# Diagonals of mean and rstd in bf16, broadcast with bf16 ones

## The edit

`dg` becomes a bf16 view of the first 256 fp32 columns of the same buffer, the identity that VectorE multiplies into it is the bf16 one, and the all-ones matrix is the bf16 one that the kernel has for other sums. The fp32 ones leave the constants, which shrink from 288 to 160 columns.

```diff
-    d_cf = nc.dram_tensor("cf", [128, 288], F32, kind="ExternalInput").ap()
+    d_cf = nc.dram_tensor("cf", [128, 160], F32, kind="ExternalInput").ap()
...
-    ones_f = cf[:, 128:256]
-    bias = cf[:, 256:288]
+    bias = cf[:, 128:160]
...
-    dg = xres[2]
+    dg = xres[2][:, 0:256].bitcast(BF16)
...
         def bcast_mean(t):
             eng.wait_ge(fin_d, NF * t + 8)
-            eng.matmul(misc[:], ones_f, dg[:], start=True, stop=True).then_inc(bc_mm, 1)
+            eng.matmul(misc[:], ones_b, dg, start=True, stop=True).then_inc(bc_mm, 1)
 
         def bcast_rstd(t):
             eng.wait_ge(fin_d, NF * t + 11)
-            eng.matmul(misc[:], ones_f, dg[:], start=True, stop=True).then_inc(bc_mm, 1)
+            eng.matmul(misc[:], ones_b, dg, start=True, stop=True).then_inc(bc_mm, 1)
...
-            eng.tensor_tensor(dg3, rows(ident_f, 128), over(nm[:], 128), ALU.mult
+            eng.tensor_tensor(dg3, rows(ident_b, 128), over(nm[:], 128), ALU.mult
                               ).then_inc(fin_d, 1)
...
-            eng.tensor_tensor(dg3, rows(ident_f, 128), over(rv[:], 128), ALU.mult
+            eng.tensor_tensor(dg3, rows(ident_b, 128), over(rv[:], 128), ALU.mult
                               ).then_inc(fin_d, 1)
```

More of the change, by code:

```diff
@@ L123, in build_program @@
     sb = E(nc.sbuf_tensor("sb", [128, TB], F32))
-    cf = E(nc.sbuf_tensor("cf_sb", [128, 288], F32))
+    cf = E(nc.sbuf_tensor("cf_sb", [128, 160], F32))
     cb = E(nc.sbuf_tensor("cb_sb", [128, 512], BF16))
@@ L699, in vector_program @@
         one = lambda a: a.rearrange("p (c one) -> p c one", one=1)
-        dg3 = dg[:].rearrange("p (c w) -> p c w", w=128)
+        dg3 = dg.rearrange("p (c w) -> p c w", w=128)
         def fin_stat(t):
@@ L1200 @@
     rows = np.arange(128)
-    cf = np.zeros((128, 288), np.float32)
+    cf = np.zeros((128, 160), np.float32)
     cf[:, 0:128] = np.eye(128)
-    cf[:, 128:256] = 1
-    cf[:, 256:288] = bbase.reshape(NN, 128).T
+    cf[:, 128:160] = bbase.reshape(NN, 128).T
     cb = np.zeros((128, 512), BF)
```

## What the kernel has to compute

```python
m = jnp.mean(x, -1); v = jnp.var(x, -1)
xn = (x - m) / jnp.sqrt(v + 1e-5)
s = einsum('bsk,nk->bsn', xn, weight * elem_mask)
y = einsum('bth,oh->bto', xn, W_base) + b_base
z = einsum('bth,erh->bter', xn, lora_A[active])
alpha = softmax(log(prior + 1e-12) + xn @ router_W.T + router_b)   # of the active experts
y = y + einsum('bteo,bte->bto', einsum('bter,eor->bteo', z, B) * 2.0, alpha)
out = x + s * silu(y)
```

## Baseline

| | us |
|---|---|
| time, median of 3 (lowest to highest) | 1925.31 (1924.82 to 1926.16) |
| span of the profiled execution, slowest core | 1928.5 |
| spans of its 8 cores | 1921.0 to 1928.5 |
| TensorE busy | 1864.9 (97%) |
| VectorE busy | 1326.6 (69%) |
| ScalarE busy | 293.3 (15%) |
| GpSimd busy | 392.9 (20%) |
| chain that ended last | PE 88%, DMA 6%, DVE 3% |

### Its profile

How to read it: one execution, slowest core, us unless ns; L and a number is a source line. 1 busy time by engine, 2 the same in 40 slices (tenths; PEclk the granted TensorE clock), 3 DMA queues, 4 the chain that set the end, 5 groups by cost and what they waited for, 6 DMA issues and landing times.

```text
span 1928.5 us, 27435 instructions; the slowest of 8 cores (1921.0 to 1928.5 us)
## 1 busy us (share of the span) xinstructions
PE 1864.9 (97%) x8716; PEld 843.1 (44%) x8716; DVE 1326.6 (69%) x2174; ACT 293.3 (15%) x332; POOL 392.9 (20%) x347
## 2 busy tenths in 40 slices
PE   3798999999999999999999999999999999999998
PEld 1343444444444444444444444444444444444443
DVE  3678778676677667666776766676677667667664
ACT  0565101111111111111111111111111111111110
POOL 3222112111112111111221111122111112211111
PEclk8899999999999999999999999999999999999999
DMA  9995465566655556565555656555555655556651
GB/s 148 154 184 118 112 204 156 161 164 153 162 143 141 130 158 164 153 161 147 140 129 156 163 154 157 152 131 140 154 163 155 155 151 134 139 153 163 154 153 33
DMA packets 103390, 286.54 MB, mean 149 GB/s; under 512 B 11728, under 2 KB 11984, under 8 KB 103248
## 3 DMA queue, kind: packets, MB, share of 16 engines
q1 hardware_dynamic: 53712, 195.32, 39.3%
q10 hardware_dynamic: 37440, 67.45, 12.2%
q0 software_dynamic: 12096, 22.03, 7.8%
HBM read 273.21 MB, written 33.55 MB: 159 GB/s over the span
## 4 chain that ended last, share of the span: by engine, by line
PE 88%; DMA 6%; DVE 3%; issue 1%; DVEq 0%; ACT 0%; POOLq 0%; ACTq 0%; SPq 0%
PE pb L431 43%; PE pb L444 41%; DMA xn<-xa 5%; PE pb L401 1%; PE pb L357 1%; DMA wbuf<-wbp 1%; DMA ring<-wp 1%; DVE gbuf L678 1%; DVE sb L585 0%; DVE pooled L635 0%; PE pb L366 0%; DVE sb L794 0%; DVE sb L588 0%; DVE gbuf L799 0%; DVE gbuf L781 0%
## 5 line engine op out<-in xcount | busy, mean ns | idle before, releaser
L431 PE MATMUL pb<-xn,wbuf 128*128 128x512 bf16 x4096 | 894.7, 380 | 4.1 <-DVE wbuf L663 4.1
L444 PE MATMUL pb<-xn,wbuf 128*128 128x512 bf16 x3712 | 821.7, 379 | 0.0
L431 PEld LDWEIGHTS pb<-xn,wbuf 128*128 128x128 bf16 x4096 | 398.8, 98 | 483.0 <-issue 10.1
L444 PEld LDWEIGHTS pb<-xn,wbuf 128*128 128x128 bf16 x3712 | 361.2, 98 | 432.3 <-issue 2.2
L1102 POOL TENSOR_TENSOR xres<-xres,gbuf 128x512 f32<-128x512 f32 x128 | 190.9, 1491 | 776.8 <-DVE gbuf L799 764.9
L585 DVE TENSOR_TENSOR sb<-wbuf 128x512 f32<-128x512 bf16 x256 | 232.4, 908 | 169.5 <-ACT wbuf L1003 112.9
L1096 POOL TENSOR_TENSOR gbuf<-gbuf,rbc 128x512 f32<-128x512 f32 x128 | 154.0, 1206 | 645.9 <-ACT gbuf L1025 645.9
L1025 ACT ACTIVATE gbuf<-gbuf,cf_sb 128x512 f32<-128x512 f32 x128 | 92.3, 722 | 873.0 <-DVE gbuf L785 810.7
L1003 ACT CAST wbuf<-ring 128x1024 bf16<-128x1024 f32 x116 | 120.8, 1041 | 614.1 <-issue 535.3
L588 DVE TENSOR_TENSOR sb<-sb 128x256 f32<-128x256 f32 x256 | 159.2, 622 | 28.1 <-DVE sb L585 1.9
L663 DVE TENSOR_TENSOR wbuf<-ring,texp 128x1024 bf16<-128x1024 f32 x128 | 160.1, 1253 | 4.8 <-DMA ring<-wp 4.2
(11 more groups left out here) (104 smaller groups left out, 452.0 us busy)
## 6 DMA issues: line engine op xcount, KB each, us to landing
ring<-mkp SPq DMA_DIRECT2D x128, 512.0 KB, 5.7
ring<-wp SPq DMA_DIRECT2D x128, 512.0 KB, 6.0
ring<-wbp SPq DMA_DIRECT2D x116, 512.0 KB, 5.2
xres<-xa ACTq DMA_DIRECT2D x128, 256.0 KB, 4.4
out<-xres ACTq DMA_DIRECT2D x128, 256.0 KB, 3.1
xn<-xa POOLq DMA_DIRECT2D x64, 256.0 KB, 9.7
wbuf<-wbp POOLq DMA_DIRECT2D x12, 256.0 KB, 10.2
gbuf<-ap_ POOLq DMA_DIRECT2D x4, 256.0 KB, 9.7
```

The source lines that it names most:

```text
L431: mm = eng.matmul(pb[g % 6][:], w[:, kc * 128:(kc + 1) * 128], xq(t, kc), start=kc == 0, stop=kc == NK - 1)
L444: eng.matmul(pb[g % 6][:], w[:, kc * 128:(kc + 1) * 128], xq(t, kc), start=kc == 0, stop=False)
```

## Measured

Run time stayed within half a per cent, down by 0.17%.

Over 20 runs each the kernel took 1923.26 us (median) after the change and 1926.07 us before it. The ratio is 0.9983, with a 95% interval of 0.9976 to 0.9989: 3.3 us less, between 2.1 and 4.6 us. Some runs are slow because one die is granted a lower clock; the ratios leave them out, and so do the medians of the experiments. The profiled execution's span was 1919.7 us, where that of before was 1928.5 us. That part is scatter of the first loads, and what follows counts from the transposes of block 0.

The account below looks back on a forecast made before the run. The prediction took TensorE to be full over the whole kernel but the startup to end on the loads of x, issued until 158.0 us. Savings of 1.4 + 1.3 = 2.7 us gave 1922.6 us, range 1918.5 to 1926.0.

Parts of the forecast that it names:

- The price of a broadcast: Each of eight broadcasts: fp32 0.86 us to the next work, bf16 0.22, so 0.64 us saved; VectorE's diagonal keeps its duration.
- Blocks 0 and 1 and the mean of block 2 bring nothing, since the loads set the time: Startup before 160 us: loads fix the stall's start, so TensorE arrives earlier and idles longer; these five broadcasts save nothing.
- The rstd broadcast of block 2 saves 1.4 us behind the idle time: Block 2, after TensorE's 4.77 us idle time: at half clock, 1.84 us to the next start becomes about 0.45.
- Block 3 saves 1.3 us: Block 3's two broadcasts, between the first matmuls of s, save 0.64 us each, 1.3 us together.
- Its own rival: Startup: the five broadcasts of blocks 0 and 1 and block 2's mean count too, so 5 to 6 us come off.
- The way to the other side: Before 168.74 us TensorE's idle time grows about 2 us, half clock behind it lasts several us longer: 1929.5 us.

## Review

### Why the total was right and the way to it was not

**The main cause.** The change takes 0.64 us of TensorE time per broadcast (0.86 to 0.22 us to the next matmul). In the startup stages of blocks 0 and 1 and in that of block 3 TensorE is what everything waits for, so there the gain arrives. With bf16 in blocks 0 and 1 alone, the time from the transposes of block 0 to those of block 1 fell from 32.12 to 30.83 us, exactly two broadcasts, and 3.2 us (2.7 without one core whose VectorE never stalled) were gone by the time the last block's LoRA rows began. With bf16 in blocks 2 and 3 alone 1.5 us were gone there, and with all eight 4.6, so the parts add up. With the whole change 4.5 us are gone between the first transposes and the end (1836.6 to 1832.1 us, means of the cores), and 3.3 us (2.1 to 4.6) in the timed runs.

**The price of a broadcast.** The forecast took 0.86 us for an fp32 broadcast and 0.22 for a bf16 one, and it said that VectorE's diagonals would stay. Both hold: 0.22 us after, and 682 and 693 ns for the diagonals, before 682 and 692. The broadcast right behind the long idle time went from 1.84 us at half clock to 0.38 (164.40 to 164.78), about the 1.4 us less that the forecast named.

**"Blocks 0 and 1 and the mean of block 2 bring nothing, since the loads set the time."** This step failed. The prediction took the last load, issued at 158 us, for a bound on TensorE. But TensorE reaches the data of that load some 28 us later: on the same core the last six matmuls of `y` that read it start at 185.96 us. In the trace of before it doesn't wait for a load once between 85 and 240 us on any core, and from the transposes of block 0 to those of block 2 it had 0.2 us of idle time per block. By the forecast's own terms five broadcasts of 0.64 us would have made the idle time behind them 3.2 us longer (it said about 2); it grew by 0.5 us, from 4.39 to 4.86 in the mean of the cores. With the two blocks in bf16 alone 2.4 us were gone at the transposes of block 2, and the idle time behind did not grow (4.26 us, 4.09 before).

What misled is the VectorE stall of 7 us. Its start is indeed set by the loads: GpSimd begins its heaped-up scalings as soon as it has issued the last one. Timelines of core 4, GpSimd and VectorE, before:

```profile
155.18 0.53 POOL L1120 DMA_DIRECT2D xn<-xa  x1 [0.90 <-DMA xn<-xa]
155.72 6.71 POOL L1096 TENSOR_TENSOR gbuf<-gbuf,rbc 128x512 f32<-128x512 f32 x6
```

```profile
155.54 6.92 DVE L719 TENSOR_TENSOR sqm<-nm 128x4 f32<-128x4 f32 x1
...
163.30 0.68 DVE L727 TENSOR_TENSOR xres<-cf_sb,nm 128x512 f32<-128x512 f32 x1
```

and after:

```profile
153.65 0.53 POOL L1119 DMA_DIRECT2D xn<-xa  x1 [1.00 <-DMA xn<-xa]
154.19 6.71 POOL L1095 TENSOR_TENSOR gbuf<-gbuf,rbc 128x512 f32<-128x512 f32 x6
```

```profile
151.96 0.68 DVE L726 TENSOR_TENSOR xres<-cb_sb,nm 128x512 bf16<-128x512 bf16 x1
...
154.07 7.11 DVE L677 TENSOR_TENSOR gbuf<-gbuf 128x512 bf16<-128x512 bf16 x1
```

But the stall is no gate at which work collects. It is 7 us put into VectorE's order wherever that stands. Before, on core 4, it hit the squaring of the mean, ahead of the diagonal of the mean. After, TensorE and VectorE had come further when it struck, the diagonal was already written, and less was left behind it. Five cores of before have the long wait of TensorE ahead of the mean's broadcast and three (the slowest, core 7, among them) ahead of that of rstd; after the change all eight have it there. The place alone is no gain, as those three took 72.0 to 73.8 us from the transposes of block 1 to those of block 3 and the five 71.4 to 72.4. What counts is that the work ahead of the stall was done sooner. That this is how the gain passes the stall is an argument from the rows; that it passes is measured, by the 3.2 us above. The length of the stall can change too: with 10.3 us added in blocks 0 and 1 it was 3.5 us instead of 7, and only 6.8 us arrived at the LoRA rows of block 3.

**"The rstd broadcast of block 2 saves 1.4 us behind the idle time."** The price was right, but less arrived. With bf16 in block 2 alone the stretch from the transposes of block 1 to those of block 3 was 71.87 us instead of 72.35; with bf16 in blocks 0 and 1 it was 70.16, and in all blocks 70.42. So block 2 gives 0 to 0.5 us. TensorE waits for VectorE twice in this stretch, about 4 to 5 us before a broadcast and some 2 us at the end of the startup, before its first masked weights. The second wait took little of the gain (2.11 us became 2.20 in the mean of the cores, and 2.35 with bf16 in block 2 alone). More went into the clock: the ten matmuls behind that wait took 2.99 us before and 3.45 after, because six cores instead of four, and for longer, ran them below the full clock (0.56 granted on four of them, where two had that before). In six kernels together that was so on 18 of 24 cores with block 2 in bf16 and on 6 of 24 with it in fp32; why it comes more often is not shown.

**"Block 3 saves 1.3 us."** Right: 16.46 us became 15.17 on six of the eight cores. The opposite test, twelve fp32 broadcasts more in block 3, lengthened this stretch by 10.3 us, and 9.6 us reached the end.

**The sum.** The forecast counted 2.7 us. Had each step been right, it would have read 2.4 us or more from blocks 0 and 1, 0 to 0.5 from block 2 and 1.3 from block 3, some 4 us, inside the 2.1 to 4.6 us that were measured. Its own rival, in which the first five count too, had blocks 0 and 1 right, but at 5 to 6 us it lies above that interval. That the forecast of 2.7 us came so near the 3.3 measured is luck: one step left 2.4 us out and another put about 1 us too much in.

**The way to the other side.** The forecast feared a half-clock stretch several us longer behind longer idle time, which would eat the gain. Behind the long idle time it did not come: after the change the six matmuls behind an idle time of 5.28 us took 2.70 us, where they took 2.77 before behind 4.77. Behind the next wait, of some 2 us, a small part of it did come, the half microsecond (2.99 to 3.45 us) named above.

### What to carry to other kernels

Whether a load bounds a stage is seen in the waits of the engine that uses it, not in the time at which the last load is issued; here those lay 28 us apart. A stall that starts at a fixed time need not swallow what another engine gains ahead of it: ask what stands behind it in the stalled engine's order, and whether the stall's length changes. A change of a few us among 1925 is best judged by the distance between two landmarks in the traces (0.01 us of scatter from the transposes of block 0 to those of block 1, but 0.3 to 1.8 us where the stall lies between the landmarks), while 5 to 11 timed runs left intervals 6 to 9 us wide. When a saving behind a wait does not arrive, look at the granted clock of the next stretch too.

### What the runs showed of the hardware

VectorE stood still for 6.05 to 7.61 us in one operation on 46 of the 48 cores whose GpSimd had six scalings ready (six kernels of eight cores each), however small the operation was (128 x 4 elements on core 4 of before, 0.16 us otherwise). It lasted about as long as GpSimd's six scalings in a row, 6.71 us, and 3.3 to 4.1 us behind three of them, 3.39 us, on six cores of the kernel with the broadcasts added in blocks 0 and 1. The stalled operation was a tensor_tensor with both inputs in SBUF each time. The Trainium skill, page "SBUF — State Buffer", section "Who interferes with whom", says that a VectorE instruction with two SBUF inputs contends with a GpSimd instruction that reads SBUF. The kind of operation agrees; the length does not stop at one instruction, as VectorE got no turn between six of them. The same section of the Trainium skill says that the issue order decides which of the two blocks; the rows don't bear that out, as VectorE's stalled operation has the earlier start on core 4 of before (155.54 against 155.72 us), though starts on GpSimd are rough.

On the other two cores there was no such stall. The two engines took turns there, as VectorE's timeline of one of them shows (core 3 with bf16 in blocks 0 and 1 alone; 0.42 us otherwise):

```profile
154.77 1.19 DVE L684 TENSOR_TENSOR gbuf<-gbuf 128x512 bf16<-128x512 bf16 x1
```

The six scalings took 7.56 and 7.48 us there, and the time from the transposes of block 1 to those of block 3 was 67.2 and 68.3 us, where the other cores of the same two kernels had 69.3 to 71.0 and 70.6 to 73.9. By these differences, an estimate, the stall costs the startup some 2 to 5 us, about as much as the whole change brings. What decides between the two ways is not shown.
